# First attention's operands made for all four batches in one stage ahead of the batch loop, and gate minima spread from bf16 parts

### What is the reference?

```python
# first attention, 16 heads of 16 features
q, k, v = split(x @ Wq), split(x @ Wk), split(x @ Wv)
scores_dot = einsum('bihd,bjhd->bhij', q, k) * scale
q_amp, k_amp = _amp_norm(q), _amp_norm(k)       # softplus, then divided by its root mean square
q_phi = pi * tanh(split(x @ Wqp)); k_phi = pi * tanh(split(x @ Wkp))
scores_phase = (einsum('bihd,bjhd->bhij', q_amp*cos(q_phi), k_amp*cos(k_phi))
              + einsum('bihd,bjhd->bhij', q_amp*sin(q_phi), k_amp*sin(k_phi))) * scale
scores = where(causal, scores_dot + lam * scores_phase, -inf)
out = einsum('bhij,bjhd->bihd', softmax(scores), v).reshape(b, s, d) @ Wo
# gated memory, 4 heads of 64 features
log_D = where(tril, cum_f[:, None] - cum_f[None, :], -inf) + ig[None, :]
m = max(log_D, -1); Dm = exp(log_D - m)
C = (q @ k.T / sqrt(64)) * Dm
h = (C / (maximum(abs(C.sum(-1)), exp(-m)) + eps)) @ v
```

### Which lines change?

A new stage, `prepare`, runs between setup and the loop. It takes the batches in the order 1, 2, 3, 0 (units u of 0 to 3), with two sets of most buffers, and makes the turned q and k operands and the values. The operands of batches 1 to 3 are stored to DRAM in pieces of 256 KB through six slots; the first unit is stored a second time, into a fifth entry. Those of batch 0 stay in SBUF. Each batch then starts with its scores, and the heads of the next batch are loaded in one transfer (5.2 MB) issued in the second gated memory. The turning of the context, the context's gates and the copy of x are placed elsewhere in the attention, and the spare matmuls of the removed part are gone. In the gated memory three of the four heads are spread with bf16 matmuls from three bf16 parts of the minima; VectorE makes the parts with four more operations per stage.

```diff
+PART_ROWS = 2 * COPY_ROW + NH
+HEADS_AT, HEADS, OUT_SLOTS = 3 * 4096, TT * 4 * S + TT * 4 * P, 6
...
+def prepare(core):
...
+    batch_of = lambda u: (u + 1) % B
+    entries = lambda u: (batch_of(u), B) if u == 0 else (batch_of(u),)
+    PROJ = [2, 5]
...
+        @block.sync
+        def _(sp):
+            def x(u):
+                if u >= 2:
+                    sp.wait_ge(core.turned, turn[u - 2].base + DC)
+                sp.dma_start(X[u % 2][:, :, :], core.dram["x"][batch_of(u)].rearrange("(t p) d -> p t d", p=P)).then_inc(x_in[u % 2], 16)
+            def values(u):
+                sp.wait_ge(raw, TT * (u + 1))
+                for entry in entries(u):
+                    sp.dma_start(heads[entry, :, TT * 4 * S:], VP.rearrange("p t c n -> p (t c n)")).then_inc(vp_out, 16)
+            x(0)
+            x(1)
+            values(0)
+            for u in range(B - 1):
+                if u + 2 < B:
+                    x(u + 2)
+                if u + 2 < B:
+                    values(u + 1)
+                for m in range(4 * TT):
+                    n = 4 * TT * u + m
+                    sp.wait_ge(ev, n + 1)
+                    for entry in entries(u):
+                        sp.dma_start(heads[entry, :, m * S:(m + 1) * S], OUT[:, n % OUT_SLOTS, :]).then_inc(out[n % OUT_SLOTS], 16)
+            for n in range(4 * TT * (B - 1) - OUT_SLOTS, 4 * TT * (B - 1)):
+                sp.wait_ge(out[n % OUT_SLOTS], stored(n))
+            sp.wait_ge(vp_out, 16 * B)
...
+        @block.tensor
+        def _(pe):
+            def project(u):
+                pe.wait_ge(x_in[u % 2], 16 * (u // 2 + 1))
+                if u >= 2:
+                    pe.wait_ge(ev, 4 * TT * (u - 1))
+                turn[u].pe(pe)
+                turn[u].wait(pe)
+                for t in range(TT):
+                    m = TT * u + t
+                    if m >= 2:
+                        pe.wait_ge(raw, m - 1)
+                        pe.wait_ge(tanh, m - 1)
+                    for i, w in enumerate((512, 512, 256)):
+                        for k in range(DC):
+                            last = pe.matmul(ps[PROJ[m % 2] + i][:, 0:w], XT[u % 2][:, k, t * P:(t + 1) * P],
+                                             core.WA[:, k, 512 * i:512 * i + w], start=(k == 0), stop=(k == DC - 1))
+                    last.then_inc(proj, 1)
+            def turn_qk(u):
+                for t in range(TT):
+                    m = TT * u + t
+                    pe.wait_ge(q3, m + 1)
+                    for i in range(4):
+                        n = 4 * m + i
+                        if n >= 2:
+                            pe.wait_ge(ev, n - 1)
+                        for j in range(4):
+                            pair = 4 * (i % 2) + j
+                            last = pe.transpose(ps[n % 2][:, j * P:(j + 1) * P],
+                                                Q3[:, m % 2, i // 2, 2 * pair:2 * pair + 2, :], core.ident[:, :])
+                        last.then_inc(tp, 1)
+            project(0)
+            for u in range(B):
+                if u + 1 < B:
+                    project(u + 1)
+                turn_qk(u)
+        @block.scalar
+        def _(act):
+            def phases(u):
+                turn[u].act(act)
+                for t in range(TT):
+                    m = TT * u + t
+                    act.wait_ge(proj, m + 1)
+                    act.activation(SN[u % 2][:, t, :], ps[PROJ[m % 2] + 1][:, :], ACT.Tanh).then_inc(tanh, 1)
+                    act.wait_ge(absraw, m + 1)
+                    last = act.activation(AMP[u % 2][:, t, :], AMP[u % 2][:, t, :], ACT.Exp, scale=-1.0)
+                core.own_act(act, last)
+                for t in range(TT):
+                    act.activation(AMP[u % 2][:, t, :], AMP[u % 2][:, t, :], ACT.Ln, bias=1.0).then_inc(lnp, 1)
+            def waves(u):
+                act.wait_ge(absph, TT * (u + 1))
+                act.activation(SN[u % 2], SN[u % 2], ACT.Sin, scale=math.pi)
+                act.activation(CS[u % 2], CS[u % 2], ACT.Sin, scale=-math.pi, bias=core.halfpi[:, :]).then_inc(sin, 1)
+            def copies(u):
+                for m in range(4 * TT):
+                    n = 4 * TT * u + m
+                    act.wait_ge(tp, n + 1)
+                    if u == B - 1:
+                        dst = QK[:, m // 4, m % 4, :]
+                    else:
+                        dst = OUT[:, n % OUT_SLOTS, :]
+                        if n >= OUT_SLOTS:
+                            act.wait_ge(out[n % OUT_SLOTS], stored(n - OUT_SLOTS))
+                    act.copy(dst, ps[n % 2][:, :]).then_inc(ev, 1)
+            phases(0)
+            for u in range(B):
+                waves(u)
+                act.wait_ge(ssq, u + 1)
+                act.activation(SS, SS, ACT.Sqrt).then_inc(rn, 1)
+                if u + 1 < B:
+                    phases(u + 1)
+                copies(u)
+        @block.vector
+        def _(dve):
+            own = core.own_dve
+            def receive(u):
+                turn[u].dve(dve)
+                for t in range(TT):
+                    m = TT * u + t
+                    dve.wait_ge(proj, m + 1)
...
+                    dve.tensor_copy(RAW[u % 2][:, t, :], ps[PROJ[m % 2]][:, :]).then_inc(raw, 1)
+                    dve.wait_ge(raw, m + 1)
+                    absolute(dve, AMP[u % 2][:, t, :], RAW[u % 2][:, t, :]).then_inc(absraw, 1)
+                    dve.wait_ge(tanh, m + 1)
+                    absolute(dve, CS[u % 2][:, t, :], SN[u % 2][:, t, :]).then_inc(absph, 1)
+            def amplitudes(u):
+                amp = AMP[u % 2]
+                for t in range(TT + 2):
...
+                dve.wait_ge(summed, TT * (u + 1))
+                dve.tensor_scalar(SS, SS, 1.0 / HD0, 1e-6, ALU.mult, ALU.add).then_inc(ssq, 1)
+            def scale(u):
+                dve.wait_ge(rn, u + 1)
+                own(dve, dve.reciprocal(RN, SS))
+                own(dve, dve.tensor_tensor(RN[:, :, H0:], RN[:, :, H0:], free(core.lam[:, :], (0, TT), (1, H0)), ALU.mult))
...
+                for t in range(TT):
+                    m = TT * u + t
+                    if t + 1 < TT:
+                        scale_amp(t + 1)
+                    dve.wait_ge(scaled, m + 1)
+                    if m >= 2:
+                        dve.wait_ge(tp, 4 * (m - 1))
+                    dve.wait_ge(q3raw, m + 1)
...
+                    dve.tensor_tensor(q[:, :, 32:48], amp, SN[u % 2][:, t, :].rearrange("p (h d) -> p h d", d=HD0),
+                                      ALU.mult).then_inc(q3, 1)
+            receive(0)
+            for u in range(B):
+                amplitudes(u)
+                if u + 1 < B:
+                    receive(u + 1)
+                scale(u)
 def attention(core, b):
...
+    QK = core.heads[:, 0:TT * 4 * S].rearrange("p (t i n) -> p t i n", t=TT, i=4)
+    VP = core.heads[:, TT * 4 * S:].rearrange("p (t c n) -> p t c n", t=TT, c=4)
...
     def tensor(pe):
-        turn.pe(pe)
-        turn.wait(pe)
...
         def scores(m):
-            w = tiles(2 * m) * P
+            n = tiles(2 * m)
             if m >= 2:
                 pe.wait_ge(ex, 2 * m - 2)
             for k in range(2):
-                r, h = slice(64 * k, 64 * k + 64), head(2 * m + k)
-                pe.matmul(ps[SB[m % 2][k]][:, 0:w], QT[r, h // 2, w - P:w], KT[r, h // 2, 0:w], start=True, stop=False)
+                r, p = slice(64 * k, 64 * k + 64), head(2 * m + k) // 2
+                h = slice(p % 4 * P, (p % 4 + 1) * P)
+                pe.matmul(ps[SB[m % 2][k]][:, 0:n * P], QK[r, n - 1, p // 4, h], QK[r, 0:n, 2 + p // 4, h], start=True, stop=False)
             for k in range(2):
-                pe.matmul(ps[SB[m % 2][k]][:, w - P:w], core.ident_bf[:, :], core.mask_bf[:, :],
+                pe.matmul(ps[SB[m % 2][k]][:, (n - 1) * P:n * P], core.ident_bf[:, :], core.mask_bf[:, :],
                           start=False, stop=True).then_inc(sc, 1)
 
...
-        for e in ev:
-            pe.wait_ge(e, 2 * TT)
         scores(0)
         scores(1)
-        spare(core, pe, PB[2], 5)
+        pe.wait_ge(ctx_in, 16 * (TT + 1))
+        turn_c.pe(pe)
         for m in range(PAIRS + 1):
+            if m == 1:
+                turn_c.wait(pe)
...
+        context_gates(pe, core, 0, ps[6]).then_inc(cg, 1)
...
     def scalar(act):
-        turn.act(act)
...
         for n in range(N + 2):
+            if n == 2:
+                turn_c.act(act)
...
+        act.wait_ge(core.stored, ROUTED * b + ROUTED)
+        act.copy(core.X[:, :, :], core.x_next).then_inc(x_copied, 1)
+        act.wait_ge(cg, 1)
+        act.activation(core.context_gates[:, :], ps[6][0:GATES, :], ACT.Identity, bias=core.gate_bias[0][:, :])
...
 def mlstm(core, which, name, head_eps, after, prefetch=None):
...
-            pe.matmul(ps[U[h % 2]][:, :], core.sel[0:NH, h, :], NMR[0:NH, :], start=True, stop=True)
```

(187 more changed lines are left out.)

18 lines of the change are left out of this document (removed).

### What does the profiler show before the change?

The page is one execution under the profiler, slowest core; times in us unless marked ns, Lnnn a source line. Parts: engine busy times, 40 slices in busy tenths (PEclk is TensorE's granted clock), DMA queues, the critical chain, the costliest instruction groups (busy, mean ns, idle before and its releaser), DMA issues. The chain is left out here.

```text
span 3059.2 us, 45649 instructions
## 1 busy us (share of the span) xinstructions
PE 2640.5 (86%) x15556; PEld 1654.3 (54%) x15556; DVE 1718.8 (56%) x3607; ACT 1495.6 (49%) x3363; POOL 964.6 (32%) x928
## 2 busy tenths in 40 slices
PE   5989889987989889978989899879899899859993
PEld 2557445454557444544566444545575444549993
DVE  4663466754754466746644467646644577545555
ACT  4735266634534366526443466427442566426651
POOL 1027321212036312221055222120164322147772
PEclk9999999999999999989999999989999999979997
DMA  3003000001003000010012000010021000057773
GB/s 86 2 22 120 32 1 1 1 8 29 22 25 127 1 1 1 1 36 1 22 66 87 0 1 1 1 36 1 22 87 65 1 1 1 1 138 226 222 220 120
DMA packets 87312, 140.30 MB, mean 46 GB/s; under 512 B 30539, under 2 KB 49685, under 8 KB 86049
## 3 DMA queue, kind: packets, MB, share of 16 engines
q1 hardware_dynamic: 81392, 125.34, 13.5%
q0 software_dynamic: 5696, 12.11, 1.3%
HBM read 124.95 MB, written 12.61 MB: 45 GB/s over the span
## 5 line engine op out<-in xcount | busy, mean ns | idle before, releaser
L1891 POOL TENSOR_TENSOR work<-work,KF 128x512 f32<-128x512 f32 x160 | 203.1, 1269 | 639.1 <-PE ps L1947 637.8
L1211 PE MATMUL ps<-parts 128*128 128x512 f32 x1440 | 351.4, 406 | 26.0 <-DVE work L1381 14.5
L1211 PEld LDWEIGHTS ps<-parts 128*128 128x128 f32 x1440 | 280.0, 196 | 99.6 <-issue 36.2
L1218 POOL TENSOR_TENSOR parts<-work,parts 128x256 fp32r<-128x256 f32 (+1 forms) x252 | 284.6, 1144 | 59.0 <-ACT parts L1661 42.2
L272 PE MATMUL ps<-ident_bf 128*128 128x512 bf16 x892 | 229.9, 404 | 71.7 <-POOL work L859 20.7
L2196 DVE TENSOR_TENSOR work<-ps,TB 128x512 f32<-128x512 f32 x320 | 205.9, 685 | 119.1 <-PE ps L1960 118.2
L2124 ACT ACTIVATE work<-work 128x512 f32<-128x512 f32 x320 | 195.4, 631 | 128.6 <-DVE work L2196 128.5
L272 PEld LDWEIGHTS ps<-ident_bf 128*128 128x128 bf16 x892 | 83.9, 103 | 208.1 <-POOL work L859 24.7
L1960 PE MATMUL ps<-work,W1S 64*128 64x512 f32 x640 | 180.7, 640 | 15.9 <-DVE work L2196 15.6
L1968 PE MATMUL ps<-work,W2B 128*64 128x512 f32 x640 | 172.7, 616 | 17.6 <-ACT work L2109 17.6
L1218 DVE TENSOR_TENSOR parts<-work,parts 128x512 fp32r<-128x512 f32 x172 | 142.9, 831 | 55.6 <-ACT parts L1327 55.0
(11 more groups left out here) (308 smaller groups left out, 5364.7 us busy)
## 6 DMA issues: line engine op xcount, KB each, us to landing
work<-in_w_e_dram SPq DMA_DIRECT2D x184, 256.0 KB, 3.3
work<-in_w_e_dram SPq DMA_DIRECT2D x40, 768.0 KB, 4.3
work<-in_w_qkv_dram SPq DMA_DIRECT2D x4, 3072.0 KB
work<-gates_dram SPq DMA_DIRECT2D x32, 256.0 KB, 3.4
tokens_dram<-X SPq DMA_DIRECT2D x8, 512.0 KB, 3.7
work<-results_dram SPq DMA_DIRECT2D x8, 512.0 KB, 5.7
work<-in_x_dram SPq DMA_DIRECT2D x5, 512.0 KB, 5.4
R<-in_ctx_dram SPq DMA_DIRECT2D x4, 512.0 KB, 4.1
```

The lines of the kernel that those rows point to most:

```text
L1211: last = pe.matmul(out, self.W[a][slot][:, at(k):at(k) + P], rhs(b, k), start=start and n == 1, stop=stop and n == 3 * len(ks))
L1218: return eng.tensor_tensor(out, x, hi.bitcast(F32), ALU.subtract)
L1891: pool.tensor_tensor(SC[:, 8 * g:8 * g + 8], SC[:, 8 * g:8 * g + 8], core.KF[:, v // 4:v // 4 + 8], ALU.add).then_inc(kf, 1)
```

### How long did it take before?

| | |
|---|---|
| median of three runs | 3066.86 us (3065.14 to 3067.3) |
| profiled execution, its own time | 3061.02 us, span 3059.2 us |
| mean granted TensorE clock | 0.951 of full speed |
| busy: TensorE, VectorE, ScalarE, GpSimd | 86%, 56%, 49%, 32% of the span |
| batch starts, first and last | 32.7 us and 2034.8 us |
| DMA over the span | 46 GB/s |

### Faster or slower?

Change in run time: +0.20%.

| | before | after |
|---|---|---|
| median, 20 runs each | 3067.19 us | 3073.89 us |
| lowest to highest | 3061.83 to 3071.92 | 3062.94 to 3081.55 |
| profiled execution, its own time | 3061.02 us | 3070.47 us |
| span | 3059.2 us | 3068.6 us |
| granted TensorE clock | 0.951 | 0.935 |

The ratio is 1.0020, 95% interval 1.0011 to 1.0029: slower by 0.2%, where 1.1% faster was forecast.

The account below looks back on a forecast made before the run. It took batch heads to be bound by operands made one step after another, with TensorE filled by spare matmuls. Batch starts -193, stage +170, spread -13 gave -36; 3 us back for the clock: 3034 us, 3000 to 3064 in 8 of 10.

Parts of the forecast that it names:

- The stage: 170 us forecast: New stage before the loop: first load and projection 28 us, second projection 18, three rounds of 35 to 45; 170 us.
- a ring: New stage: projecting, scaling, turning and copying wait on each other across units, so they do not overlap; about 19 plus 14 us.
- 18 us behind the first: New stage: the second projection was to take 18 us after a first load and projection of about 28 us.
- some 41 each: New stage: three rounds after the second projection, put at 35 to 45 us with the last scaling.
- the strongest way to a slower kernel: New stage: every store round stalls TensorE and ScalarE, stage 215 us, kernel 3080 us; slower by any way had chance 0.11.
- 28 us for the first unit's: New stage: storing the first unit's 8.4 MB through six slots was to take 28 us, lengthening the copy phase.
- A rate of 300 GB/s: Stores in the new stage: DMA rate taken from 125.34 MB moved in 13.5% of the span.
- The batch starts: 48 us saved in each batch forecast: Head of each batch: first transposed probabilities after about 8.5 us instead of 56.7, saving 48 us four times, 193 us.
- the time of the context's transposes: Head of each batch: context transposes ran at 41.3 us in the old order, putting probabilities about 8.5 us after the start.
- The spread: 13 us forecast: Gated memory: bf16 halves float32 spreads of 1.05 us per head, three heads in eight stages, saving about 13 us.
- The clock: 3 us forecast at the batch starts: Batch starts: a colder TensorE clock was to give back 3 us of the gain.
- The forecast's last term: Loop: loading the next batch's heads was to hide behind the second memory and the routing.

### Why was the prediction wrong?

**Main cause.** The kernel became 0.2% slower since the new stage costs 201.6 us and takes only 192.2 us out of the rest. Two waits that the forecast had not seen make the difference between that and a gain: in the new stage, the copies that bring the turned x out of PSUM queued behind other work of ScalarE and VectorE, and at the batch starts GpSimd's scatter of slot ids to DRAM slowed the load of the context, which TensorE needs next. With the copies moved ahead the kernel took 3054.6 us, with the scatter held back until the context had landed 3049.6 us, and with both 3032.7 us, a ratio of 0.9893 to the kernel before. That this lies next to the forecast of 3034 us is luck: the stage still costs some 185 us there, and some 216 us come out of the rest, where the forecast had 203.

**The stage: 170 us forecast, 201.6 measured.** This term failed most. The forecast rightly called the stage a ring, in which a projection waits for older copies and a turning for the next unit's receipt. It missed the order of work inside ScalarE's and VectorE's own programs. It gave the second projection 18 us behind the first; that took 33.8 us (60.8 to 94.6), since TensorE waited 12.4 us for a copy of 0.57 us that ScalarE had in its program behind logarithms, sines and a square root; VectorE's half of the copy ended only 0.4 us earlier. The same copy cost 5.2 and 6.0 us in the next two rounds. The three rounds behind the second projection took 51, 45 and 43 us where some 41 each had been put in. Moving the copies ahead alone was worth 16 us. Some 10 us of the excess over 170 belong neither to these copies nor to the stores below, and their cause stays open. The Trainium skill says of ScalarE and VectorE in "TensorE: Matmul & The Clock Gate" (section "Architectural detail: the array is 16× 32×32, not 1× 128×128"): "ACT/DVE are strict FIFO". The trace agrees: ScalarE began the copy at 73.48 us, though its input had been in PSUM since about 61.7, and its work before the copy followed without a gap from 63.35 on.

**Overlap.** The forecast was right that the stage hides little: with the overlap taken out it takes 209.3 us against 196.2 from the first turning to the first scores, and the kernel is 8.6 us slower.

**The stores.** The forecast named stalls at the stores as the strongest way to a slower kernel, and gave 28 us for the first unit's. The size was off: the first round of turning and copying took 17.7 us, and 12.3 us with the second store of that unit moved to the stage's idle start. With six slots the last copy waits only for the stores of the tenth of sixteen pieces, and the queues were still busy at 378 GB/s until about 125 us, beside the next unit's work. So the time did end on the other side, but not by that way: the second store holds 5.3 of the stage's 196 us, and the turnings of the last unit, which stores nothing, are no shorter than those of the second (11.6 us each). A rate of 300 GB/s worked out from the whole span was also low: a load of 5120 KB landed in 14.9 us, 352 GB/s.

**The batch starts: 48 us saved in each batch forecast.** The first batch saved 47.4 us. The others saved 40.9, 43.5 and 47.0, since the context came late by 9, 7 and 5 us (their old heads had taken 59 to 61 us, which hides a part of that). The step that failed is that the forecast took the time of the context's transposes from the first batch of the old order, where nothing waited for the load. The old trace already showed the slower load: in its second and third batch TensorE's weight loads waited for the context until 12.7 and 13.5 us after the first transfer. Nor did the forecast ask what would start at that moment once memsets and projection were gone. With the scatter behind the load the context was turned 7.3 us into the second batch instead of 16.45, and the kernel gained 22.7 us. The Trainium skill says in "DMA: Bandwidth & Descriptors" (section "Issuing engines are not separate DMA queues") that transfers started by ScalarE, SyncE or GpSimd run on the same 16 DMA engines and interleave. The trace agrees: a scatter issued by GpSimd delayed loads issued by SyncE by up to 9 us.

**The spread: 13 us forecast.** This was right within the noise. The old float32 spread put back cost 10.4 us (some 4 to 17 by the intervals), and the first gated memory is 1.8 us shorter in the trace (44.7 us where it took 46.5).

**The clock: 3 us forecast at the batch starts.** The granted clock was 0.83 over the stage's 200 us and 0.57 over the first 18 us of the second batch, where the old heads of 54 us, with their spare matmuls, had 0.97, 0.91 and 0.84 in the first, second and last batch. The forecast had nothing for the clock in the stage. What either costs was not tried.

The forecast's last term, that the load of the next batch's 5.2 MB of operands hides behind other work, held: the loop's end, from the last count of tokens to the next batch's start, took 5.0 us before and after.

### What carries over to other kernels?

In a software pipeline, go through each engine's own program in order: a copy of half a microsecond that releases the matrix engine belongs ahead of long work on the same engine, and a price of the stage has to follow all in-order queues, not the bottleneck's alone. When work at the head of a loop body goes away, look at what becomes first, and which transfers now start together with the one it waits for; and read its price from the later rounds of the loop too, not from the first alone. Compare with the stage run serially before a pipeline is trusted: here overlap hid 37 us and its order cost 24 of them.

### What did the runs show of the hardware?

- A scatter of 0.01 MB can hold up a load of 1 MB. In the second batch of the changed kernel the indirect writes of the ids ran beside 1.05 MB of context, and TensorE could turn the context 16.45 us after the batch's first transfer, against 7.3 us with the scatter held back. In the first batch the same scatter, whose rows lie one behind the other there, did no harm (7.4 us), and each of its eight transfers landed in 3.5 us (median) instead of 8.3. The time of its start does not explain this: in the kernel before, it began 2.8 us after the first transfer in each of the first three batches, and the context was there by 8.5 us in the first but waited for until 12.7 and 13.5 us in the next two. Whether the order of the rows makes the difference was not tried.
- The clock at which a burst of matmuls begins changes its length. In the stage without overlap a projection took 17.45 us at a granted clock of 1.00, all of it at 2.4 GHz, behind turnings that ended 0.7 us earlier. In the changed kernel the same projection took 20.45 us at 0.85, a part of it at 1.2 GHz, behind 12.4 us of idling. A short wait alone does not save this: with the copies moved ahead, the third unit's projection waited only 0.7 us and still took 19.7 us at 0.88, behind a stretch of 4.1 us at 0.50 in which TensorE was busy for 1.9 us. Nor does the view explain every long projection: the first one of the stage without overlap took 19.8 us though the view gives 1.00 for it. The windows view of the changed kernel (stretch; its length; busy us of each engine; granted clock; DMA share; GB/s) shows the idle stretch, the projection and the whole stage:

```profile
60.80:74.10 13.30, 0.90 (x10) 0.66 (x8) 10.58 (x19) 11.89 (x14) 0.00 (x0) 0.71 0.56 198
74.10:94.60 20.50, 20.45 (x48) 10.12 (x48) 7.15 (x16) 4.93 (x8) 0.00 (x0) 0.85 0.00 1
...
34.20:234.30 200.10, 130.78 (x480) 78.22 (x480) 107.05 (x192) 102.42 (x144) 27.11 (x35) 0.83 0.32 116
```
